# A fused graph layer on one core: VectorE's one-hots one slot earlier, the edge bounds moved into the front, v read out between its steps

## The chip, the cores and the metric

The kernel is one program on one core of a Trainium2 chip. Five engines run their own instruction lists side by side and meet at semaphores: TensorE (PE, matrix products), VectorE (DVE), ScalarE (ACT), GpSimd (POOL) and SyncE (SP), which here only starts transfers. What counts is the device time of one execution in microseconds (us). Three executions of the kernel before took 641.96, 638.0 and 640.42 us, median 640.42 us. The profiled execution took 640.75 us.

## The reference, cut to what matters

1250 rows of 512 numbers and 20,000 edges, sorted by destination. `xn` is the normalised input.

```python
# graph part: mean over incoming edges, then a 512x512 product
agg = segment_sum(xn[src], dst) / max(deg, 1)
gnn = xn + alpha * (agg @ W.T + b)
# attention part: 8 heads of 64, features by a 64x256 matrix
qkv = layernorm(xn) @ Wqkv + bqkv            # q, k, v
q_ = exp(q @ Pmat - max);  k_ = exp(k @ Pmat - max)
attn = (q_ @ (k_.T @ v)) / (q_ @ (sum(k_) + 1e-6))
y = xn + attn @ Wproj + bproj
mix = y + gelu(layernorm(y) @ W1 + b1) @ W2 + b2
x = x + gnn + mix
# experts: each row goes through one of 8 matrices, chosen by its first number
out = x + layernorm(x) @ W_expert[bin(layernorm(x)[:, 0])]
```

## The kernel before, in words

The rows are cut into ten tiles of 125 (index `t` or `u`), in three groups of 4, 4 and 2 tiles (index `j` or `n` in the front). Precision is kept by splitting each fp32 matrix into a high and a low part, so a product is three products (`split_product`, L1300).

**The front** (to about 69 us). VectorE turns the edge lists into columns (L912, L913), adds up the two bias rows (L917), then normalises the three groups (statistics L889 to L892, `first_variances`; rows L936, `first_rows`; GpSimd makes the reciprocal roots between them, L601). TensorE transposes the rows; ScalarE writes them as `hTh` and `hTf` (L747, L749); VectorE subtracts to get the low parts `hTl` (L948) and the low halves of the rows for the graph part, `x16` (L952), both in `low_rows(j)`. SyncE writes `x16` to memory as `x_rows`. Then VectorE computes the bounds, that is, which stretch of the edge list each tile of destinations needs: five operations on `rrow` [10, 160] (L973 to L979) and eleven small ones (L982 to L994), then the low parts of the two bias rows (L998), and two small row vectors (L1001, L1003).

**The v stage.** TensorE computes ten tiles of v with `split_product`. A tile goes into one of four work banks of the accumulator; the bank is free for the fifth tile when VectorE has read the first one out with the bias added (L1061). That read waits for the row of zeros to have been stored in memory and for `bias_rows`, because `brow` lies where v goes.

**The graph part** is woven into everything from the last v tile to the end of attention. It has 30 pieces, three for each tile of destinations. For a piece, GpSimd gathers 6 x 125 rows of `x_rows` by index into one half of `ring` (L620 copies the indices, L625 starts each of 6 gathers); VectorE builds six one-hot matrices `oh` [125, 6 x 125] in one operation (L1018, in `mask_piece`, called by `masks`); TensorE multiplies and adds up (L1341, L1343, in `sum_piece`). `ring` and `oh` have two halves, used in turn, so GpSimd and VectorE may start on piece k once TensorE has used piece k - 2 (`used_half`). The table `PIECE_AT` says in which slot of the program each piece stands: `("v", 9)`, `("qk", p, j)` in a block of queries and keys, `("it", p, t)` in the attention of a pair of heads, and so on. All engines walk through the same slots in the same order.

**The blocks of queries and keys.** For each of four pairs of heads (`p`), six groups (`j` 0 to 5: three groups of rows, q and k in turn) are computed: TensorE does 12 products (L1300) and then the slot's graph work; ScalarE copies one half out (L788) and VectorE the other half (L1098, in `qk_rest`), after ScalarE. `qk_rest` begins each slot `j` with `masks(("qk", p, j))` and then waits for ScalarE. Groups 0 and 1 of the next pair stand at the end of the attention of a pair, groups 2 to 5 after it.

Of the kernel before, what the change touches and what calls it, by code (L numbers as in the profile page):

```python
# [14 lines left out]
F32 = mybir.dt.float32  # L15
# [42 lines left out]
def build(nc, x, src, dst, alpha, gW, gb, Wqkv, bqkv, Pm, Wp, bp, W1, b1, W2, b2, g1, be1, g2, be2, FW, out):  # L58
# [139 lines left out]
    def at(name, shape, dtype, offset):  # L198
        return nc.alloc_sbuf_tensor_at(name, shape, dtype, offset=offset)
# [35 lines left out]
    gws = at("gws", [128, C, D], F32, o_e)  # L235
    brow = at("brow", [1, 3, D], F32, o_v + QUART)
    bhi = at("bhi", [1, 2, D], F32R, o_v + QUART + 3 * D * 4)
    gwT = at("gwT", [128, C, D], F32, o_g)
# [135 lines left out]
    with ExitStack() as ctx:  # L374
# [83 lines left out]
        def read_out(ins, key):  # L458

            ins.then_inc(bank_read[plan.order[key][1]], 1)  # L460

        def evacuated(eng, key):

            _, bank, before = plan.order[key]
            eng.wait_ge(bank_read[bank], before + 1)
# [3 lines left out]
        def _(sp):  # L469
# [17 lines left out]
            for j, row in enumerate((gb, b2, bp)):  # L487
                sp.dma_start(brow[0:1, j, :], row.unsqueeze(0)).then_inc(ld["bias"], 16)
            load_x(1)
# [78 lines left out]
        def _(gp):  # L568
# [41 lines left out]
            gp.wait_ge(bounds_ready, 1)  # L610
            gp.wait_ge(ld["x16_out"], 32 * 3)
            filled(gp, ("hT", C - 1, 2))

# [88 lines left out]
        def _(sc):  # L702
# [50 lines left out]
            sc.wait_ge(pads_set, 3)  # L753
            nc.scalar.copy(bhi[:, :, :], brow[0:1, 1:3, :]).then_inc(bias_high, 1)
            for j in range(2):
                nc.scalar.copy(bhl[64 * j:64 * j + 1, :], brow[0:1, 1 + j, :]).then_inc(bias_high, 1)
            sc.wait_ge(ld["wv"], 16)
# [120 lines left out]
        def _(ve):  # L878
# [8 lines left out]
            def statistics(rows, g):  # L887
# [3 lines left out]
                for t in tiles(g):  # L891
# [21 lines left out]
            read_out(nc.vector.tensor_copy(icol[0:T, 0:ET].rearrange("p (a b) -> p a b", b=ROW), cols[:, 1]),  # L913
                     "edge_cols")
            ve.wait_ge(ld["bias"], 16 * 4)
            nc.vector.tensor_scalar(alc[:, 1:2], alc[:, 0:1], 1.0 / XS, None, ALU.mult).then_inc(alpha_ready, 1)
# [40 lines left out]
            first_variances(0)  # L957
            first_rows(0)
            bank = filled(ve, "params")
            read_out(nc.vector.tensor_copy(prmc[:, :], bank[:, 0:32]), "params")  # L960
            for g in range(1, 3):
                ve.wait_ge(ld_x[g], 32)
                first_variances(g)
            for g in range(1, 3):
                first_rows(g)
            ve.wait_ge(wv_high, 1)
            nc.vector.tensor_tensor(wvl[:, :, :], wvs[:, :, :], wvh[:, :, :].bitcast(F32),
                                    ALU.subtract).then_inc(wv_split, 1)
            for j in range(3):
                low_rows(j)  # L970

            bank = filled(ve, "edge_range")
            nc.vector.tensor_scalar(rrow[:, 0, :], bank[0:NT, 0:ET], t0[:, 1:2], None, ALU.is_lt)  # L973
            read_out(nc.vector.tensor_scalar(rrow[:, 1, :], bank[0:NT, ET:2 * ET], t0[:, 0:1], None, ALU.is_ge),
                     "edge_range")
            evacuated(ve, "edge_range")
            link(nc.vector.tensor_tensor(rrow[:, 2, :], rrow[:, 0, :], rrow[:, 1, :], ALU.mult))
            nc.vector.tensor_tensor(rrow[:, 3, :], rrow[:, 2, :], order[:, 0].rearrange("t b a -> t (b a)"), ALU.mult)
            link(nc.vector.tensor_tensor(rrow[:, 4, :], rrow[:, 2, :], order[:, 1].rearrange("t b a -> t (b a)"),  # L979
                                         ALU.mult))  # L980

            nc.vector.reduce_max(rsm[:, 0:1], rrow[:, 3, :], AX)  # L982
# [10 lines left out]
            nc.vector.tensor_scalar(bounds[:, 0:1], rsm[:, 5:6], -1.0, float(ETP), ALU.mult, ALU.add)  # L993
            nc.vector.tensor_scalar(bounds[:, 1:2], rsm[:, 4:5], 1.0 - PIECES, None, ALU.add).then_inc(bounds_ready, 1)  # L994

            for j in range(2):
                ve.wait_ge(bias_high, 3)
                low = nc.vector.tensor_tensor(bhl[64 * j + 32:64 * j + 33, :], brow[0:1, 1 + j, :],  # L998
                                              bhi[0:1, j, :].bitcast(F32), ALU.subtract)
            low.then_inc(bias_rows, 1)  # L1000
# [52 lines left out]

            ve.wait_ge(bias_rows, 1)
            ve.wait_ge(rows_out["zero"], 32)
            ve.wait_ge(ld["bvb"], 16)
            nc.vector.memset(v65[:, :, :, DH:DH + 1], 1.0)
            for t in range(NT):
                masks(("v", t))
                bank = filled(ve, ("v", t))  # L1060
                read_out(nc.vector.tensor_tensor(v65[:, t, :, 0:DH],  # L1061
                                                 bank[0:T, :].rearrange("p (h e) -> p h e", e=DH),
                                                 bvb[:, :].rearrange("p (h e) -> p h e", e=DH), ALU.add), ("v", t))
                gnn_rows(("v", t))
                if t >= NT - C:
                    c = t - (NT - C)
                    ve.wait_ge(wqk_high, c + 1)
                    nc.vector.tensor_tensor(wqkl[:, c, :], wqk[:, c, :], wqkh[:, c, :].bitcast(F32),
                                            ALU.subtract).then_inc(wqk_split, 1)
# [17 lines left out]

            def qk_rest(p, js):

                for j in js:  # L1090
                    n, w = qk_groups[j]
                    c0, cn = CH[n]
                    masks(("qk", p, j))
                    ve.wait_ge(q_high, p * len(qk_groups) + j + 1)
                    bank = filled(ve, ("qk", p, n, w))
                    for i in range(2):
                        r, o = slice(DH * i, DH * i + DH), slice(DH * (1 - i), DH * (1 - i) + DH)
                        ins = nc.vector.scalar_tensor_tensor(  # L1098
                            out=qkT[w][o, i, c0:c0 + cn], in0=bank[r, 0:cn], scalar=bqkc[r, w * C + p:w * C + p + 1],
                            in1=qkT[w][r, i, c0:c0 + cn].bitcast(F32), op0=ALU.add, op1=ALU.subtract)  # L1100
                    read_out(ins, ("qk", p, n, w))
                    gnn_rows(("qk", p, j))

            qk_rest(0, range(6))
            for p in range(PAIRS):
                for t in range(NT):
                    masks(("it", p, t))
                    for w, name in enumerate(("kf", "qf")):
# [17 lines left out]
                if p < PAIRS - 1:  # L1126
                    qk_rest(p + 1, range(2))
                masks(("it", p, NT))
                if p:
# [7 lines left out]
                if p < PAIRS - 1:  # L1137
                    qk_rest(p + 1, range(2, 6))

# [440 lines left out]
```

## Time and profile before

| | before |
|---|---|
| median of 3 executions | 640.42 us |
| profiled execution | 640.75 us |
| its span on the core | 638.9 us |
| PE busy | 568.7 us, 89% |
| DVE busy | 307.9 us, 48% |
| ACT busy | 204.8 us, 32% |
| POOL busy | 247.0 us, 39% |
| mean granted clock of PE | 0.958 |

The span is the time from the first to the last instruction of the profiled execution; the 1.85 us above it are start and end. Busy shares are averages over stages.
### The profile page before, as it was taken

What the parts mean: (1) busy time and instruction counts of PE and PEld (TensorE: products, weight loads), DVE (VectorE), ACT (ScalarE), POOL (GpSimd) and SP (SyncE); (2) the same over time, 40 slices, a digit from 0 to 9 for tenths busy, and PEclk for the clock granted to TensorE, in tenths of its full rate; (3) what the DMA queues carried; (4) which work ended last, traced back from release to release, by engine and by line L of the source; (5) the groups of instructions that cost most, each with busy time, mean ns of one, the idle gap of its engine ahead of it and who ended that gap; (6) DMA issues with size and microseconds to landing.
All of it is one profiled execution on the core that took longest, in us unless ns stands there. A gap on an engine that the chain in (4) does not pass through costs nothing. (4 is left out here: it accounts for less than half of the span.)

```text
span 638.9 us, 8861 instructions
## 1 busy us (share of the span) xinstructions
PE 568.7 (89%) x3200; PEld 443.6 (69%) x3200; DVE 307.9 (48%) x586; ACT 204.8 (32%) x382; POOL 247.0 (39%) x312
## 2 busy tenths in 40 slices
PE   2679999999999988999989999999999999619994
PEld 1558677867787866887768688777888889514441
DVE  5983536643645344553545363576934615240111
ACT  2961134532433322333233420348311412201110
POOL 3306364655565654565646450011001001033772
PEclk9688999999999998999999999999999999957998
DMA  8477255564656664565679830008100072783651
GB/s 235 158 240 203 80 149 156 172 173 140 177 171 167 174 176 111 149 188 150 171 233 298 284 103 17 0 1 270 24 1 0 5 256 65 262 305 114 195 190 48
DMA packets 35946, 96.04 MB, mean 150 GB/s; under 512 B 5166, under 2 KB 5406, under 8 KB 35778
## 3 DMA queue, kind: packets, MB, share of 16 engines
q0 software_dynamic: 17520, 56.58, 30.2%
q1 hardware_dynamic: 18383, 38.89, 19.3%
q8 instruction: 27, 0.44, 0.3%
q14 instruction: 16, 0.13, 0.1%
HBM read 82.64 MB, written 13.65 MB: 151 GB/s over the span
## 5 line engine op out<-in xcount | busy, mean ns | idle before, releaser
L625 POOL DMA_INDIRECT ring<-x_rows,idx x180 | 179.3, 996 | 69.6 <-issue 45.7
L1341 PE MATMUL bank<-ring,oh 125*125 125x512 f16 x360 | 93.8, 398 | 13.8 <-DVE oh L1018 12.3
L811 ACT ACTIVATE ering<-bank,nmax 125x256 f32<-125x256 f32 x160 | 62.9, 475 | 101.0 <-PE bank L1292 45.1
L1114 DVE TENSOR_REDUCE nmax<-bank 125x2 f32<-125x512 f32 x80 | 51.4, 685 | 45.0 <-PE bank L1292 44.9
L659 POOL TENSOR_SCALAR tmp<-mv 125x4 f32<-125x4 f32 (+1 forms) x6 | 1.5, 248 | 165.7 <-DVE mv L892 108.8
L1341 PEld LDWEIGHTS bank<-ring,oh 125*125 125x125 f16 x360 | 36.4, 139 | 33.0 <-DVE oh L1018 15.7
L1292 PE MATMUL bank<-fw,yT 128*128 x104 | 48.4, 611 | 0.5 <-issue 0.5
L620 POOL COPY idx<-icol 128x6 int32 x30 | 5.6, 188 | 98.7 <-PE bank L1343 76.9
L1414 PE MATMUL bank<-v,ering 125*128 125x65 f32 x320 | 41.9, 274 | 0.7 <-ACT ering L811 0.7
L1414 PEld LDWEIGHTS bank<-v,ering 125*128 125x128 f32 x320 | 39.0, 192 | 1.1 <-issue 1.0
L1292 PE MATMUL bank<-kv,eqT 128*125 128x65 f32 x320 | 38.7, 268 | 0.0
L1292 PEld LDWEIGHTS bank<-kv,eqT 128*125 128x125 f32 x320 | 37.8, 188 | 0.6 <-issue 0.5
L1098 DVE SCALAR_TENSOR_TENSOR qT<-bank,prmc,qT 64x500 fp32r<-64x500 f32 (+1 forms) x24 | 15.6, 650 | 46.2 <-ACT qT L788 45.9
L860 ACT ACTIVATE gf<-bank,prmc 128x500 f32<-128x500 f32 (+1 forms) x24 | 14.5, 610 | 71.0 <-PE bank L1300 71.0
L1292 PE MATMUL bank<-gwT,aggT 128*125 128x512 f32 x80 | 36.4, 597 | 0.5 <-ACT aggT L720 0.5
L1085 DVE COPY eqT<-bank 128x500 f32<-128x500 f32 x40 | 27.1, 676 | 19.1 <-PE bank L1308 19.1
L1300 PE MATMUL bank<-hTh,wqkh 128*128 128x500 f32 (+1 forms) x96 | 35.6, 370 | 0.0
L1343 PEld LDWEIGHTS bank<-one,oh 125*125 125x125 f16 x180 | 24.9, 138 | 14.8 <-issue 0.8
L1278 DVE TENSOR_TENSOR res<-bank,res 128x512 f32<-128x512 f32 x13 | 9.0, 692 | 53.3 <-PE bank L1292 53.3
L1292 PEld LDWEIGHTS bank<-fw,yT 128*128 128x128 f32 x104 | 19.5, 197 | 21.2 <-issue 21.2
L1300 PE MATMUL bank<-hTl,wqkh 128*128 128x500 f32 (+1 forms) x96 | 33.9, 353 | 0.0
L1300 PE MATMUL bank<-h2h,w1h 128*128 128x500 f32 (+1 forms) x96 | 33.8, 352 | 0.0
(224 smaller groups left out, 1238.0 us busy)
## 6 DMA issues: line engine op xcount, KB each, us to landing
fw<-in_L_ffn_W SPq DMA_DIRECT2D x3, 1024.0 KB, 7.6
fw<-in_L_ffn_W SPq DMA_DIRECT2D x1, 3072.0 KB, 16.6
ring<-x_rows,idx POOLq DMA_INDIRECT x180, 3.7
gst<-in_x SPq DMA_DIRECT2D x10, 224.0 KB
acc_kept<-gst SPq DMA_DIRECT2D x10, 224.0 KB
acc<-acc_kept SPq DMA_DIRECT2D x1, 2240.0 KB
wqk<-in_L_mix_Wqkv SPq DMA_DIRECT2D x1, 2048.0 KB, 10.0
w1s<-in_L_mix_W SPq DMA_DIRECT2D x1, 2048.0 KB, 27.1
```

The costliest lines, as they stand in the source:

```text
L625: gp.indirect_dma_start(out=ring[:, b, :].bitcast(F32), out_offset=None, in_=d_x16, in_offset=bass.IndirectOffsetOnAxis(ap=idx[:, b:b + 1] ...
L811: e = nc.scalar.activation(ering[:, 2 * (t % 2) + w, i * NF:(i + 1) * NF], bank[0:T, i * NF:(i + 1) * NF], ACT.Exp, bias=nmax[:, g % 4, i: ...
L860: read_out(nc.scalar.activation(gf[:, m, 0:cn], bank[:, 0:cn], ACT.Gelu, bias=b1c[:, m:m + 1]), ("up", n, m))
L1085: read_out(nc.vector.tensor_copy(eqT[:, :, t * T:(t + 1) * T], bank[:, 0:2 * FC * T].rearrange("p (f t) -> p f t", t=T)), ("qT", p, t))
L1098: ins = nc.vector.scalar_tensor_tensor(out=qkT[w][o, i, c0:c0 + cn], in0=bank[r, 0:cn], scalar=bqkc[r, w * C + p:w * C + p + 1], in1=qkT[w ...
L1114: nc.vector.tensor_reduce(out=nmax[:, g % 4, :], in_=bank[0:T, :].rearrange("p (i f) -> p i f", i=2), op=ALU.max, axis=AX, negate=True).th ...
L1278: read_out(nc.vector.tensor_tensor(res[:, s, :], bank[:, :], res[:, s, :], ALU.add), ("ffn", s))
L1292: ins = nc.tensor.matmul(out_, a, b, start=(n == 0), stop=(n == len(pairs) - 1))
L1300: ins = nc.tensor.matmul(out_, a, b, start=(start and i + j == 0), stop=(stop and 3 * i + j == n - 1))
L1341: nc.tensor.matmul(P[AGG][0:T, :], oh[:, b, :], ring[0:T, b, k * D:(k + 1) * D], start=opens and k == 0, stop=False, skip_group_check=True)
L1343: ins = nc.tensor.matmul(P[DEG][0:T, 0:1], oh[:, b, :], one16[:, 0:1], start=opens, stop=False, skip_group_check=True)
L1414: ins = nc.tensor.matmul(P[bank_][:, a * (DH + 1):(a + 1) * (DH + 1)], ering[:, 2 * (t % 2), a * 128:(a + 1) * 128], v65[:, t, 2 * p + i, ...
```

## The change

- The five `rrow` operations go to a place right after the edge columns, before the bias rows. The eleven small ones go between `first_variances(0)` and `first_rows(0)`.
- In `low_rows` order, VectorE reads out v tiles 0 and 1 after `low_rows(1)`, and v tile 2 after `low_rows(2)`. Tiles 3 to 9 stay in their slots. The wait for the stored row of zeros is gone.
- `brow` moves from the place of v to a place at the end of `ring` and `oh`, which is free in the front, and has its third row on partition 64. So the read-outs of v need not wait for it, but GpSimd waits for `bias_rows` before its first gather.
- The high part of the bias rows is no longer written twice by ScalarE: `bhi` is gone.
- `qk_rest` makes the one-hots of slot `j + 1` before it waits in slot `j`. The last slot of a call makes those of the slot that follows the call.

```diff
-    brow = at("brow", [1, 3, D], F32, o_v + QUART)
-    bhi = at("bhi", [1, 2, D], F32R, o_v + QUART + 3 * D * 4)
+    brow = at("brow", [65, 3, D], F32, o_x + ROWS)
...
             gp.wait_ge(bounds_ready, 1)
             gp.wait_ge(ld["x16_out"], 32 * 3)
+            gp.wait_ge(bias_rows, 1)
...
-            nc.scalar.copy(bhi[:, :, :], brow[0:1, 1:3, :]).then_inc(bias_high, 1)
...
+            def v_rows(t):
+                bank = filled(ve, ("v", t))
+                read_out(nc.vector.tensor_tensor(v65[:, t, :, 0:DH], ...
+
+            low_rows(0)
+            low_rows(1)
+            ve.wait_ge(ld["bvb"], 16)
+            nc.vector.memset(v65[:, :, :, DH:DH + 1], 1.0)
+            v_rows(0)
+            v_rows(1)
+            low_rows(2)
+            v_rows(2)
+            ve.wait_ge(bias_high, 2)
...
-            ve.wait_ge(bias_rows, 1)
-            ve.wait_ge(rows_out["zero"], 32)
...
             for t in range(NT):
                 masks(("v", t))
-                bank = filled(ve, ("v", t))
...
+                if t >= 3:
+                    v_rows(t)
...
-            def qk_rest(p, js):
-
-                for j in js:
+            def qk_rest(p, js, then):
+
+                places = [("qk", p, j) for j in js] + [then]
+                masks(places[0])
+                for j, after in zip(js, places[1:]):
                     n, w = qk_groups[j]
                     c0, cn = CH[n]
-                    masks(("qk", p, j))
+                    masks(after)
                     ve.wait_ge(q_high, p * len(qk_groups) + j + 1)
...
-            qk_rest(0, range(6))
+            qk_rest(0, range(6), ("it", 0, 0))
...
                 if p < PAIRS - 1:
-                    qk_rest(p + 1, range(2))
-                masks(("it", p, NT))
+                    qk_rest(p + 1, range(2), ("it", p, NT))
...
-                    qk_rest(p + 1, range(2, 6))
+                    qk_rest(p + 1, range(2, 6), ("it", p + 1, 0))
```

VectorE's order at the end of the front before. The first rows are `low_rows(1)` and `low_rows(2)`, then come the bounds:

```order
L948 TENSOR_TENSOR hTl<-hTf,hTh 128x500 x4
L952 SCALAR_TENSOR_TENSOR x_51<-hn,r_123,x_51 125x512 x4
L948 TENSOR_TENSOR hTl<-hTf,hTh 128x250 x4
L952 SCALAR_TENSOR_TENSOR x_51<-hn,r_123,x_51 125x512 x2
L973 TENSOR_SCALAR rrow<-bank,t_145 10x160
...
L994 TENSOR_SCALAR bounds<-rsm 10x1
L998 TENSOR_TENSOR bhl<-brow,bhi 1x512 x2
L1001 SCALAR_TENSOR_TENSOR nm_125<-mv,rst 125x10
L1003 TENSOR_SCALAR r1p<-rst 125x10
L1057 MEMSET v_69 125x80
L1061 TENSOR_TENSOR v_69<-bank,bvb 125x8x64 x7
```

The same place in the changed kernel (its lines are numbered a little higher):

```order
L958 TENSOR_TENSOR hTl<-hTf,hTh 128x500 x4
L962 SCALAR_TENSOR_TENSOR x_51<-hn,r_122,x_51 125x512 x4
L1001 MEMSET v_68 125x80
L994 TENSOR_TENSOR v_68<-bank,bvb 125x8x64 x2
L958 TENSOR_TENSOR hTl<-hTf,hTh 128x250 x4
L962 SCALAR_TENSOR_TENSOR x_51<-hn,r_122,x_51 125x512 x2
L994 TENSOR_TENSOR v_68<-bank,bvb 125x8x64
L1009 TENSOR_TENSOR bhl<-brow,bhl 1x512 x2
L1012 SCALAR_TENSOR_TENSOR nm_124<-mv,rst 125x10
L1014 TENSOR_SCALAR r1p<-rst 125x10
L994 TENSOR_TENSOR v_68<-bank,bvb 125x8x64 x4
```

Three read-outs of v have come ahead, two of them before the last group's low rows, and the sixteen operations of the bounds have gone.

VectorE's order in the first block of queries and keys before, slots 0 to 3; `oh` are the one-hots of pieces 1 and 2, and `qT`, `kT` the read-outs:

```order
L1098 SCALAR_TENSOR_TENSOR qT_70<-bank,prmc,qT_70 64x500 x2
L1015 ISA
L1018 ISA
L1018 SCALAR_TENSOR_TENSOR oh<-dcol,iota 125x750
L1023 REGISTER_ALU
L1098 SCALAR_TENSOR_TENSOR kT_71<-bank,prmc,kT_71 64x500 x2
L1098 SCALAR_TENSOR_TENSOR qT_70<-bank,prmc,qT_70 64x500 x2
...
L1018 SCALAR_TENSOR_TENSOR oh<-dcol,iota 125x750
L1023 ISA
L1035 COMPARE_AND_BRANCH
L1098 SCALAR_TENSOR_TENSOR kT_71<-bank,prmc,kT_71 64x500 x2
```

And in the changed kernel:

```order
L1029 SCALAR_TENSOR_TENSOR oh<-dcol,iota 125x750
L1034 REGISTER_ALU
L1105 SCALAR_TENSOR_TENSOR qT_69<-bank,prmc,qT_69 64x500 x2
L1105 SCALAR_TENSOR_TENSOR kT_70<-bank,prmc,kT_70 64x500 x2
...
L1029 SCALAR_TENSOR_TENSOR oh<-dcol,iota 125x750
L1034 ISA
L1046 COMPARE_AND_BRANCH
L1105 SCALAR_TENSOR_TENSOR qT_69<-bank,prmc,qT_69 64x500 x2
L1105 SCALAR_TENSOR_TENSOR kT_70<-bank,prmc,kT_70 64x500 x2
```

Each `oh` has moved ahead of one read-out.

## Rows read from the trace of the kernel before

**Rows 1.** The page, busy time, share and instructions of each engine.
```profile
PE 568.7 (89%) x3200; PEld 443.6 (69%) x3200; DVE 307.9 (48%) x586; ACT 204.8 (32%) x382; POOL 247.0 (39%) x312
```

**Rows 2.** PE's waits, whole span: line, what ended them, total us, times, longest.
```profile
PE bank L1341 <- DVE oh L1018: 12.3, 9, 2.6
...
PE bank L1341 <- DMA ring<-x_rows,idx: 1.4, 2, 0.8
```

**Rows 3.** Timeline of PE, v stage: start us, length us, instruction, [idle before, releaser].
```profile
29.77 0.76 PE L1300 MATMUL bank<-wvh,hTh 128*125 128x512 f32 x1 [1.61 <-DVE hTl L948]
...
43.21 0.40 PE L1300 MATMUL bank<-wvl,hTh 128*125 128x512 f32 x1
43.45 0.39 PE L1300 MATMUL bank<-wvh,hTl 128*125 128x512 f32 x1
47.84 0.76 PE L1300 MATMUL bank<-wvh,hTh 128*125 128x512 f32 x1 [4.00 <-DVE v L1061]
48.82 0.63 PE L1300 MATMUL bank<-wvh,hTl 128*125 128x512 f32 x1
49.25 0.63 PE L1300 MATMUL bank<-wvh,hTh 128*125 128x512 f32 x1
...
68.76 0.65 PE L1341 MATMUL bank<-ring,oh 125*125 125x512 f16 x2
```

**Rows 4.** Windows: stretch, its length, busy times (instructions), granted clock, DMA share, GB/s.
```profile
48.50:52.50 4.00, 4.00 (x11) 3.10 (x10) 0.98 (x2) 0.00 (x0) 3.05 (x4) 0.50 0.74 219
...
240.60:243.80 3.20, 3.20 (x11) 1.87 (x10) 0.70 (x2) 0.00 (x0) 0.00 (x0) 0.50 0.15 59
```

**Rows 5.** Timeline of DVE, beginning of the front.
```profile
8.43 0.15 DVE L916 TENSOR_SCALAR alc<-alc 128x1 f32<-128x1 f32 x1 [1.57 <-DMA brow<-in_L_mix_bproj]
...
13.54 0.16 DVE L933 SCALAR_TENSOR_TENSOR nm<-mv,rst 125x4 f32<-125x4 f32 x1 [1.23 <-POOL rst L601]
...
22.95 0.36 DVE L941 TENSOR_TENSOR r<-tmp,rst 125x4 f32<-125x4 f32 x1
```

**Rows 6.** Timeline of DVE, end of the front.
```profile
37.73 1.41 DVE L948 TENSOR_TENSOR hTl<-hTf,hTh 128x250 fp32r<-128x250 f32 x4
...
40.37 0.37 DVE L973 TENSOR_SCALAR rrow<-bank,t 10x160 f32<-10x160 f32 x1
...
41.99 0.31 DVE L982 TENSOR_REDUCE rsm<-rrow 10x1 f32<-10x160 f32 x1
...
44.03 1.38 DVE L998 TENSOR_TENSOR bhl<-brow,bhi 1x512 fp32r<-1x512 f32 x2
...
47.03 0.66 DVE L1061 TENSOR_TENSOR v<-bank,bvb 125x512 f32<-125x512 f32 x1 [1.33 <-DMA residual_rows<-bhl]
```

**Rows 7.** Timeline of PE, four of its nine waits for one-hots.
```profile
78.71 0.65 PE L1341 MATMUL bank<-ring,oh 125*125 125x512 f16 x2 [1.28 <-DVE oh L1018]
...
240.37 1.01 PE L1341 MATMUL bank<-ring,oh 125*125 125x512 f16 x2 [2.56 <-DVE oh L1018]
...
330.57 0.65 PE L1341 MATMUL bank<-ring,oh 125*125 125x512 f16 x2 [2.08 <-DVE oh L1018]
...
374.91 0.65 PE L1341 MATMUL bank<-ring,oh 125*125 125x512 f16 x2 [0.72 <-DVE oh L1018]
```

**Rows 8.** Timeline of DVE, read-outs ahead of two one-hots, and their idle time.
```profile
76.19 1.49 DVE L1098 SCALAR_TENSOR_TENSOR qT<-bank,prmc,qT 64x500 fp32r<-64x500 f32 x2 [5.57 <-ACT qT L788]
77.72 0.94 DVE L1018 SCALAR_TENSOR_TENSOR oh<-dcol,iota 125x750 f16<-125x750 f16 x1
...
237.85 1.49 DVE L1098 SCALAR_TENSOR_TENSOR kT<-bank,prmc,kT 64x500 fp32r<-64x500 f32 x2 [1.22 <-ACT kT L788]
```

**Rows 9.** Timeline of POOL: start of the gathers; last gather of piece 0.
```profile
45.92 0.19 POOL L620 COPY idx<-icol 128x6 int32 x1 [21.82 <-DMA x_rows<-x]
...
53.57 0.94 POOL L625 DMA_INDIRECT ring<-x_rows,idx  x1 [0.30 <-issue]
```

**Rows 10.** The instructions of `ring`: its gathers' time from issue to landing, whole span.
```profile
DMA to landing us min/median/max: 3.2/3.7/12.0
```

More of the change, by code:

```diff
@@ L235, in build @@
     gws = at("gws", [128, C, D], F32, o_e)
-    brow = at("brow", [1, 3, D], F32, o_v + QUART)
-    bhi = at("bhi", [1, 2, D], F32R, o_v + QUART + 3 * D * 4)
+    brow = at("brow", [65, 3, D], F32, o_x + ROWS)
+    assert o_x + ROWS + 3 * D * 4 <= o_idx
     gwT = at("gwT", [128, C, D], F32, o_g)
@@ L487, in _ @@
             for j, row in enumerate((gb, b2, bp)):
-                sp.dma_start(brow[0:1, j, :], row.unsqueeze(0)).then_inc(ld["bias"], 16)
+                part = 64 * (j // 2)
+                sp.dma_start(brow[part:part + 1, j, :], row.unsqueeze(0)).then_inc(ld["bias"], 16)
             load_x(1)
@@ L753, in _ @@
             sc.wait_ge(pads_set, 3)
-            nc.scalar.copy(bhi[:, :, :], brow[0:1, 1:3, :]).then_inc(bias_high, 1)
             for j in range(2):
-                nc.scalar.copy(bhl[64 * j:64 * j + 1, :], brow[0:1, 1 + j, :]).then_inc(bias_high, 1)
+                nc.scalar.copy(bhl[64 * j:64 * j + 1, :], brow[64 * j:64 * j + 1, 1 + j, :]).then_inc(bias_high, 1)
             sc.wait_ge(ld["wv"], 16)
@@ L914, in _ @@
                      "edge_cols")
+            bank = filled(ve, "edge_range")
+            nc.vector.tensor_scalar(rrow[:, 0, :], bank[0:NT, 0:ET], t0[:, 1:2], None, ALU.is_lt)
+            read_out(nc.vector.tensor_scalar(rrow[:, 1, :], bank[0:NT, ET:2 * ET], t0[:, 0:1], None, ALU.is_ge),
+                     "edge_range")
+            evacuated(ve, "edge_range")
+            link(nc.vector.tensor_tensor(rrow[:, 2, :], rrow[:, 0, :], rrow[:, 1, :], ALU.mult))
+            nc.vector.tensor_tensor(rrow[:, 3, :], rrow[:, 2, :], order[:, 0].rearrange("t b a -> t (b a)"), ALU.mult)
+            link(nc.vector.tensor_tensor(rrow[:, 4, :], rrow[:, 2, :], order[:, 1].rearrange("t b a -> t (b a)"),
+                                         ALU.mult))
             ve.wait_ge(ld["bias"], 16 * 4)
@@ L957, in _ @@
             first_variances(0)
[L958 to L980, printed above, removed]
             nc.vector.reduce_max(rsm[:, 0:1], rrow[:, 3, :], AX)
@@ L994, in _ @@
             nc.vector.tensor_scalar(bounds[:, 1:2], rsm[:, 4:5], 1.0 - PIECES, None, ALU.add).then_inc(bounds_ready, 1)
+            first_rows(0)
+            bank = filled(ve, "params")
+            read_out(nc.vector.tensor_copy(prmc[:, :], bank[:, 0:32]), "params")
+            for g in range(1, 3):
+                ve.wait_ge(ld_x[g], 32)
+                first_variances(g)
+            for g in range(1, 3):
+                first_rows(g)
+            ve.wait_ge(wv_high, 1)
+            nc.vector.tensor_tensor(wvl[:, :, :], wvs[:, :, :], wvh[:, :, :].bitcast(F32),
+                                    ALU.subtract).then_inc(wv_split, 1)
+            def v_rows(t):
+                bank = filled(ve, ("v", t))
+                read_out(nc.vector.tensor_tensor(v65[:, t, :, 0:DH],
+                                                 bank[0:T, :].rearrange("p (h e) -> p h e", e=DH),
+                                                 bvb[:, :].rearrange("p (h e) -> p h e", e=DH), ALU.add), ("v", t))
+            low_rows(0)
[7 more added lines that the diff above has]
+            ve.wait_ge(bias_high, 2)
             for j in range(2):
-                ve.wait_ge(bias_high, 3)
-                low = nc.vector.tensor_tensor(bhl[64 * j + 32:64 * j + 33, :], brow[0:1, 1 + j, :],
-                                              bhi[0:1, j, :].bitcast(F32), ALU.subtract)
+                r = slice(64 * j, 64 * j + 1)
+                low = nc.vector.tensor_tensor(bhl[64 * j + 32:64 * j + 33, :], brow[r, 1 + j, :],
+                                              bhl[r, :].bitcast(F32), ALU.subtract)
             low.then_inc(bias_rows, 1)
@@ L1052, in gnn_rows @@
                     nc.vector.reciprocal(degc[:, u % 2, 1:2], degc[:, u % 2, 0:1]).then_inc(degree_ready, 1)
-            ve.wait_ge(bias_rows, 1)
-            ve.wait_ge(rows_out["zero"], 32)
-            ve.wait_ge(ld["bvb"], 16)
-            nc.vector.memset(v65[:, :, :, DH:DH + 1], 1.0)
             for t in range(NT):
                 masks(("v", t))
-                bank = filled(ve, ("v", t))
-                read_out(nc.vector.tensor_tensor(v65[:, t, :, 0:DH],
-                                                 bank[0:T, :].rearrange("p (h e) -> p h e", e=DH),
-                                                 bvb[:, :].rearrange("p (h e) -> p h e", e=DH), ALU.add), ("v", t))
+                if t >= 3:
+                    v_rows(t)
                 gnn_rows(("v", t))
@@ L1102, in qk_rest @@
                     gnn_rows(("qk", p, j))
-            qk_rest(0, range(6))
+            qk_rest(0, range(6), ("it", 0, 0))
             for p in range(PAIRS):
                 for t in range(NT):
-                    masks(("it", p, t))
+                    if t:
+                        masks(("it", p, t))
                     for w, name in enumerate(("kf", "qf")):
@@ L1126, in _ @@
                 if p < PAIRS - 1:
-                    qk_rest(p + 1, range(2))
-                masks(("it", p, NT))
+                    qk_rest(p + 1, range(2), ("it", p, NT))
+                else:
+                    masks(("it", p, NT))
                 if p:
```

## The prediction

> **What bounds the kernel now.** I read the page first. PE is busy for 568.7 of 638.9 us, with DVE, ACT and POOL at or under half [rows 1]. So time comes back only where PE stands still or runs at its lower clock, and the question for each part of the change is which of PE's pauses it takes away. The list of PE's waits gives the two that it touches. Nine waits for one-hots come to 12.3 us [rows 2], and one wait of 4.00 us in the v stage ends when DVE reads out a tile of v [rows 3]. The timelines then say what DVE did just before each of them, and the windows say at which clock PE ran. The gathers matter as a possible next bound: PE waits only 1.4 us for them in the whole span [rows 2].
>
> **The v stage.** PE ends its fourth tile at 43.84 (43.45 + 0.39) and stands until 47.84, because the fifth needs the bank of the first [rows 3]. The first product of v was at 29.77 [rows 3], so the first tile had been there for long; DVE was at the last low rows from 37.73, at the bounds from 40.37, at the bias rows from 44.03, and then 1.33 us at the wait for the stored zeros [rows 6]. When PE goes on it runs at the lower clock: the window 48.5 to 52.5 has 0.50 [rows 4]. One product then begins every 0.43 us (48.82 to 49.25) and not every 0.24 us (43.21 to 43.45) [rows 3].
>
> After the change DVE reads tiles 0 and 1 after `low_rows(1)`, while PE is at tile 2 or 3. Tile 2 is read after the last low rows, and tile 3 after the bias rows. The low rows of the second group then end at 37.73 + 1.3 (below), a read-out takes 0.66 and the last low rows 2.64 (37.73 to 40.37) [rows 6]. So DVE has read tiles 0 and 1 by about 41, tile 2 by 44, and tile 3, after another 1.5 us of bias rows, by 46.5. PE wants these banks at about 45, 48, 51 and 53. So the pause of 4.00 us goes. The lower clock that followed it goes with it: some 4.8 us (47.84 to about 52.6) in which products took 0.43 and not 0.24, so 4.8 x 0.19 / 0.43 = 2.1 us. **Together -6.1 us.** If the clock nevertheless falls somewhere in this stretch, the 2.1 us stay; if it rises earlier in the first tiles than it did, up to about 1 us more comes, an estimate from the same two spacings.
>
> **What the moved bounds cost ahead of it.** Here DVE sets the pace: what it does later, the transposes, the `hTh` rows and the first tile of v do later. The five `rrow` operations take 41.99 - 40.37 = 1.62 us [rows 6]. They go into DVE's idle 1.57 us before 8.43 [rows 5], but the small product that feeds them ends only inside that gap. The bounds for this are 0.05 and 1.62; I take 0.5, nearer the covered end, since most of the gap is still to come when the product ends. The eleven small ones take 44.03 - 41.99 = 2.04 us [rows 6], and go into the 1.23 us in which DVE waits for GpSimd's roots before 13.54 [rows 5]: +0.8. **Together +1.3 us.**
>
> A row and a rule bear on this place. A two-input operation of DVE on [125, 4] took 0.16 us at 13.54 and 0.36 us at 22.95 [rows 5], so something there can hold it for 0.2 us. The Trainium skill (SBUF — State Buffer, the section on SBUF's two separate sides) says that DVE and GpSimd share a port pair as an exclusive lock, which a DVE operation with two SBUF inputs needs against a GpSimd operation that reads SBUF, and that the loser blocks for the whole of it. By that rule the bounds now stand beside GpSimd's roots and would be held, and the front would be later by a further 0.2 to 1 us, an estimate; the sum would be about 0.6 us worse. The 0.16 us at 13.54 were already spent beside the second of the roots, so I add nothing.
>
> **Masks in the blocks.** Before, DVE makes a one-hot after the read-out of the slot before, which itself waits for ACT: at 76.19 the read-out begins after 5.57 us of idle time, at 77.72 the one-hot, and PE stands 1.28 us until 78.71 [rows 7, 8]. Moved ahead of that read-out, the 0.94 us fall into the idle time. Of PE's nine waits, eight are in slots of a block or in the first slot after it; the ninth, 0.72 us at 374.91, is elsewhere and stays [rows 7]. Gain: 12.3 - 0.7 = **-11.6 us**. Where it is tightest, the idle time that takes the one-hot is 1.22 us, before 237.85 [rows 8]. The half of `oh` is always free by then, since piece k - 2 was used at least a slot before. At 240.37 the pause of 2.56 us was followed by the lower clock, 0.50 from 240.6 to 243.8 [rows 4, 7]; without the pause half of these 3.2 us comes back: **-1.6 us**.
>
> **Gathers.** GpSimd's first gather was released at 45.92 by the landing of `x_rows` [rows 9]. The last rows of `x16` now come later by 1.3 us of front and 1.4 us of two read-outs of 0.66 and a small memset: +2.7. The added wait for `bias_rows` ends near 45.5, ahead of that landing (48.6), so it costs nothing. Piece 0's last gather is issued by 53.57 + 0.94 + 2.7 = 57.2 [rows 9], lands 3.7 us later [rows 10] at 60.9, and PE wants it at 68.76 - 4.8 = 64.0 [rows 3]. If landing took the longest of the trace, 12.0 us [rows 10], the last would be there at 69.2. PE uses the six in turn, some 0.5 us each, so it would lose up to 2.7 us. I take 0, by the median, since the two reads of `x` that run beside are small. After the slot of 330.57 come the loads of `Wp`, `x` and `W1`, and PE's 1.4 us of waits for gathers [rows 2]. PE now comes to this place 2.08 us earlier relative to the loads, though the gather starts earlier too. Between 0 and 2.1 us are given back; **+0.7**, the lower third, because the gathers move ahead with PE.
>
> **At nothing:** ACT's dropped copy of the bias rows (ACT then waits for PE anyway); the wait for the zeros, which is counted in the pause; DVE's 0.94 us ahead of a read-out, whose bank PE wants four groups later.
>
> **The sum.** -6.1 + 1.3 - 11.6 - 1.6 + 0.7 = -17.3 us. Against the profiled execution's 640.75 us this gives 623.4; the median of 640.42 is 0.3 lower, so I say 623.
>
> **Rivals.**
> - *The gathers become the bound* after the front and near 350 us. For it: they start 2.7 us later while PE comes 4.8 us earlier, and landing can take 12.0 us [rows 10]. Against it: 3.1 us of margin at the usual landing. It would take back 2.7 us at piece 0 and 1.4 us more after the slot of 330: 4 us, so 627. Chance 0.15.
> - *The v stage gains little*: the pause only moves, to the next bank or to the low rows of the last group (needed by tile 8, ready at about 43), and the clock stays low after it. Then -11.6 - 1.6 + 1.3 + 0.7 = -11.2: 629. The order of DVE speaks against it. Chance 0.09.
> - *The one-hots don't come earlier in fact*, because DVE is held in front of them by a half in use or by the loop's branches. Then only the front counts, -4.8: 636. Chance 0.03.
> - *Slower: PE keeps the lower clock through v.* Ten tiles of 12 products and one set of transposes then take their 0.43 us spacing throughout. Of the 120 products some 25 were slow before: 11 in the 4.8 us after the pause, and as an estimate about as many at the start. The other 95 products at 0.19 us more each are 18 us lost, and the transposes as an estimate 3 us. Against -13.2 + 1.3 + 0.7 - 4.0 for the rest this gives 646. It decides from about 80 more products at the lower clock. Against it: PE rose within 5 us of going on at 47.84, with the same products, and an unbroken stage gives it less reason to stay down. Chance 0.02.
> - *No change*, by terms that cancel: 0.01 beside the tail of the others.
>
> My forecast has 0.70. **The range.** Its own: run to run the median moves by some 1 us, the front by 1 us either way, the give-back by 1.4: 620.5 to 626. Taking in the gathers and the beginning of the v rival, 619.5 to 628 holds 8 in 10. About 1% (6.4 us) is what a measurement of this kernel tells from no change. Faster by more: all cases up to 634, 0.94. Within: the third rival and no change, 0.04. Slower: 0.02.
>
> **What would show it.** In the new profile: PE's wait in L1300 for v is gone, and the granted clock stays at 1.0 from the first tiles of v to past 244. PE's waits for one-hots fall from nine to one, 12.3 to under 1.5 us. The eleven small operations stand at about 13 us and the first product of v starts near 31. The first gather starts at 48 to 49, and PE's waits for `ring` stay under 3 us. The first piece begins near 64 and not at 68.76. I would be wrong if PE waits for `ring` at pieces 0 to 2, if DVE's read-outs now hold PE's banks, or if the clock falls at a new place.

## The result, and the profile after

The change makes the kernel faster: 619.36 us median of four executions (618.49 to 620.03) against 641.19 us for the kernel before beside it. The ratio is 0.9654, with a 95% interval of 0.9623 to 0.9684. The range on record began at 619.5, so the time lies 0.14 us outside it, and the gain is 21.8 us where 17.3 were forecast. The profiled execution took 619.47 us, with a span of 617.7 us against 638.9. In a later group of runs the changed kernel took 619.89 us (618.67 to 623.36, six executions), so the distance to the range is smaller than what two groups differ by.

The page of the changed kernel, busy time of each engine. PE's busy time is 7.4 us less than in [rows 1], although it does the same work: less of it ran at the lower clock (mean granted clock 0.970, 0.958 before).

```profile
PE 561.3 (91%) x3200; PEld 440.2 (71%) x3200; DVE 307.7 (50%) x586; ACT 203.6 (33%) x381; POOL 248.0 (40%) x312
```

The list of PE's waits in the changed kernel. The two rows that the change aimed at are gone, the one-hots [rows 2] and the tile of v [rows 3]: not one of the nine waits for one-hots is left. New is a wait for ScalarE, two times with 1.2 us the longest. The wait for `hTl` is the one before the first product of v, 1.6 us before.

```profile
PE bank L1309 <- DVE hTl L958: 2.4, 1, 2.4
PE bank L1301 <- ACT ering L812: 1.6, 2, 1.2
PE bank L1350 <- DMA ring<-x_rows,idx: 0.7, 1, 0.7
```

Where the 21.2 us of span came from can be read by milestones, because PE starts each of the 30 pieces of the graph part at a place that both timelines show.

| stretch | before, us | after, us | difference | forecast |
|---|---|---|---|---|
| to piece 0 | 68.76 | 62.61 | -6.15 | -4.8 |
| piece 0 to 25 | 271.03 | 256.17 | -14.86 | -13.2 |
| piece 25 to 27 (the loads) | 25.06 | 24.21 | -0.85 | +0.7 |
| piece 27 to 28 | 10.06 | 10.61 | +0.55 | 0 |
| piece 28 to the end | 263.99 | 264.10 | +0.1 | 0 |

Timeline of PE in the changed kernel: its first product of v, the first of the fifth tile, and its first piece. They answer to 29.77, 47.84 and 68.76 in [rows 3]; between them there is no pause at all.

```profile
31.11 0.47 PE L1309 MATMUL bank<-wvh,hTh 128*125 128x512 f32 x1 [2.42 <-DVE hTl L958]
...
44.03 0.39 PE L1309 MATMUL bank<-wvh,hTh 128*125 128x512 f32 x1
...
62.61 0.65 PE L1350 MATMUL bank<-ring,oh 125*125 125x512 f16 x2
```

Windows of the same stretch: only the first has the lower clock, 0.50, where before there were two such stretches in the v stage, from its start to 35.7 and from the pause to 52.8. The low stretch among the first tiles is against the forecast, which had 1.0 from there on. It is not there in every execution: the last line is the same window in a second profile of the changed kernel (`after_again` below).

```profile
31.60:34.80 3.20, 3.20 (x9) 2.41 (x9) 3.20 (x6) 3.20 (x6) 0.00 (x0) 0.50 1.02 416
35.00:62.00 27.00, 27.00 (x126) 21.67 (x126) 18.08 (x31) 12.25 (x20) 10.60 (x12) 1.00 0.68 206
```
```profile
31.60:34.80 3.20, 3.19 (x14) 2.62 (x15) 2.91 (x5) 3.20 (x7) 0.00 (x0) 1.00 1.02 418
```

Timeline of DVE in the changed kernel. The small operations of the bounds stand between 12.96 and 14.89, and the read-outs of v tiles 0, 1, 2 and 3 begin at 39.11, 39.70, 42.93 and 45.52. They end at 39.78, 40.38, 43.62 and 46.21; the forecast had them done by 41, 41, 44 and 46.5.

```profile
12.96 0.30 DVE L968 TENSOR_REDUCE rsm<-rrow 10x1 f32<-10x160 f32 x1
...
14.57 0.15 DVE L978 TENSOR_TENSOR rsm<-rsm 10x1 f32<-10x1 f32 x1
...
14.89 0.14 DVE L943 SCALAR_TENSOR_TENSOR nm<-mv,rst 125x4 f32<-125x4 f32 x1
...
39.11 0.67 DVE L994 TENSOR_TENSOR v<-bank,bvb 125x512 f32<-125x512 f32 x1
...
39.70 0.68 DVE L994 TENSOR_TENSOR v<-bank,bvb 125x512 f32<-125x512 f32 x1
...
42.93 0.69 DVE L994 TENSOR_TENSOR v<-bank,bvb 125x512 f32<-125x512 f32 x1
...
45.52 0.69 DVE L994 TENSOR_TENSOR v<-bank,bvb 125x512 f32<-125x512 f32 x1 [0.20 <-DVE r1p L1014]
```

Timeline of POOL: the first gather is released at 47.23, where it was 45.92 [rows 9] and 48.6 was expected. The row names a product of v as the releaser, for which GpSimd does not wait in the program; that it was the landing of `x_rows`, as before, is likely but not shown.

```profile
47.23 0.19 POOL L622 COPY idx<-icol 128x6 int32 x1 [21.80 <-PE bank L1309]
```

### The profile page after: what moved, and what is told of

The parts are those of the page before. It is cut to its first block, busy times and chain, and to the rows that moved or that the text cites. A ratio compares the mean times of both kernels' runs of the same rounds, so it can differ in the third digit from the quotient of the medians.

```text
span 617.7 us, 8861 instructions
## 1 busy us (share of the span) xinstructions
PE 561.3 (91%) x3200; PEld 440.2 (71%) x3200; DVE 307.7 (50%) x586; ACT 203.6 (33%) x381; POOL 248.0 (40%) x312
## 4 chain that ended last, share of the span: by engine, by line
PE 52%; DMA 3%; issue 3%; DVE 2%; POOL 1%; ACT 1%; POOLq 0%; DVEq 0%; SPq 0%; ACTq 0%
PE bank L1309 24%; PE bank L1301 16%; PE bank L1350 5%; PE bank L1317 3%; PE bank L1423 2%; DMA ring<-x_rows,idx 2%; DMA ys<-y_rows,token 1%; POOL ring L627 1%; PE bank L1489 0%; DMA y_rows<-hn 0%; PE bank L1505 0%; DVE attl L1158 0%; ACT hn L707 0%; DVE x L1178 0%; ACT ering L812 0%
## 5 line engine op out<-in xcount | busy, mean ns | idle before, releaser
L1350 PE MATMUL bank<-ring,oh 125*125 125x512 f16 x360 | 91.6, 392 | 0.8 <-DMA ring<-x_rows,idx 0.7
L1350 PEld LDWEIGHTS bank<-ring,oh 125*125 125x125 f16 x360 | 36.5, 137 | 17.3 <-issue 2.9
L622 POOL COPY idx<-icol 128x6 int32 x30 | 7.1, 236 | 74.2 <-PE bank L1352 52.4
```

The costliest lines, as they stand in the source:

```text
L1350: nc.tensor.matmul(P[AGG][0:T, :], oh[:, b, :], ring[0:T, b, k * D:(k + 1) * D], start=opens and k == 0, stop=False, skip_group_check=True)
```

## Experiments

Each kernel ran beside the kernel before. Times are medians; the kernel before had 641.6 us in the first group, 640.76 in the second and 641.32 in the third.

### The two halves of the change

**Front kept, one-hots in their own slots.**

```diff
-            def qk_rest(p, js, then):
...
-                masks(places[0])
-                for j, after in zip(js, places[1:]):
+            def qk_rest(p, js):
+
+                for j in js:
                     n, w = qk_groups[j]
                     c0, cn = CH[n]
-                    masks(after)
+                    masks(("qk", p, j))
```

> The changed kernel with the one-hots of the blocks back in their own slots; its front is kept. Theory A (a removed wait gives back more than its listed idle time, since PE also starts anew after it): the eight steps between the pieces of the two traces come to 14.9 us, so 619.4 + 14.9 = 634.3. Theory B (a wait is worth its listed idle time, as I predicted, 11.6 us and 1.6 us of clock): 632.6. Both: PE's list shows eight or nine waits for one-hots, some 12 us. On the clock: if the pause of 2.6 us at piece 16 is what lowered it, 0.50 is seen again for a few us after piece 16 begins; if that was chance, not.

634.64 us, ratio 0.9885 (0.9825 to 0.9945). The median is that of theory A (634.3), but luck had a part: the profiled execution, 637.12 us, is the slowest of the four, and the lower clock came back twice in it. From piece 0 to 25 it takes 17.9 us longer than the changed kernel. Pieces 16 and 24 took 5.91 and 4.75 us where 3.1 is usual, and from their starts to the next pieces 4.75 us more went by in all than in the changed kernel. The other 13.2 us compare with 11.58 us of listed waits. So the listed time is too small for what the waits cost, by 1.6 us over eight waits.

PE's waits in this kernel, its pause before piece 24, and two windows at the lower clock:

```profile
PE bank L1346 <- DVE oh L1029: 12.3, 9, 2.6
```
```profile
325.82 1.11 PE L1346 MATMUL bank<-ring,oh 125*125 125x512 f16 x2 [2.08 <-DVE oh L1029]
```
```profile
234.30:240.50 6.20, 6.20 (x20) 3.84 (x21) 0.87 (x2) 0.00 (x0) 0.17 (x1) 0.50 0.09 33
326.00:329.00 3.00, 3.00 (x10) 1.80 (x10) 1.08 (x2) 2.18 (x5) 0.00 (x0) 0.50 1.04 330
```

**Only the one-hots ahead.** The kernel before, with the new `qk_rest` and its calls and nothing else of the change.

```diff
-            def qk_rest(p, js):
+            def qk_rest(p, js, then):
...
-                    masks(("qk", p, j))
+                    masks(after)
```

> The kernel before with nothing but the one-hots one slot ahead. Theory A: 641.2 - 14.9 = 626.3, and perhaps 0.5 us less from the stretch with the weight loads. Theory B: 641.2 - 13.2 = 628.0. PE's wait of 4.0 us in the v stage stays and the lower clock after it; the first piece begins at 68.8.

626.35 us, ratio 0.9780 (0.9716 to 0.9843). The four executions lie between 625.38 and 629.38, so their times alone don't decide between 626.3 and 628.0; the milestones do. Piece 0 stands at 68.62 as before, and from piece 0 to 25 it takes 256.13 us against 271.03: 14.9 us, theory A's number. All eight steps are shortened by the same amounts, to 0.03 us, as in the changed kernel. The pause in the v stage is longer than before, although PE's clock was not low ahead of it. Timeline of PE:

```profile
37.07 0.49 PE L1304 MATMUL bank<-wvh,hTh 128*125 128x512 f32 x1 [1.50 <-ACT hTf L749]
...
47.87 0.76 PE L1304 MATMUL bank<-wvh,hTh 128*125 128x512 f32 x1 [4.97 <-DVE v L1061]
```

PE was quicker through the first tiles and then stood 4.97 us, until the same moment, 47.87, as in [rows 3]. Before the change DVE alone set that moment, so the clock ahead of it was worth nothing. After the change, when PE no longer waits there, it can count. This kernel has the front of the kernel before, and yet its first tiles ran at the full clock. So the long low stretch among the first tiles of the kernel before was not owed to its program.

**Why a wait is worth more than its listed time.** End of a group of queries and start of piece 1, timeline of PE in the kernel before:

```profile
77.05 0.39 PE L1300 MATMUL bank<-hTh,wqkl 128*128 128x500 f32 x1
```

And in the changed kernel:

```profile
70.89 0.39 PE L1309 MATMUL bank<-hTh,wqkl 128*128 128x500 f32 x1
71.11 0.59 PE L1350 MATMUL bank<-ring,oh 125*125 125x512 f16 x2
```

Without a wait the piece begins 0.22 us after the last product began. With the wait it begins at 78.71, which is 1.66 after: 1.44 us are lost. The list counts only from the modelled end of the last product (77.05 + 0.39) and says 1.28 [rows 7]. A few hundredths more go into the first pair of the piece (0.65 and not 0.59). For each of the eight waits the step is longer by 0.14 to 0.21 us than the list says, 1.4 us together, and the steps between the others give the last 0.2. That is the 1.6 us by which the term of the one-hots was too small.

### The parts of the front

**Bounds late, read-outs early.** The sixteen operations leave their two early places (those removals are not printed) and come behind the read-out of tile 2.

```diff
...
             v_rows(2)
+            bank = filled(ve, "edge_range")
+            nc.vector.tensor_scalar(rrow[:, 0, :], ...
...
+            nc.vector.tensor_scalar(bounds[:, 1:2], ...).then_inc(bounds_ready, 1)
             ve.wait_ge(bias_high, 2)
```

> The changed kernel with the sixteen operations of the bounds after the read-out of v tile 2, none in the early front. Theory C (early in the front VectorE sets the pace, and the moved bounds cost 1.3 us there; the v stage needs only the early read-outs): the first product of v begins at 29.8 and not at 31.1, no wait for a bank of v, 618.1 us. Rival D (the bounds must be early, or tile 3 is read too late, or the gathers start too late): PE waits for a bank near 50, or for ring at pieces 0 to 2; 619.4 to 623. First gather: at 47 to 49 in both.

619.37 us, ratio 0.9658 (0.9598 to 0.9719): no different from the changed kernel, and 1.3 us above what theory C gave. Its mechanism holds and its time does not. The first product of v begins 1.0 us earlier, and no bank of v is waited for:

```profile
30.11 0.46 PE L1309 MATMUL bank<-wvh,hTh 128*125 128x512 f32 x1 [1.61 <-DVE hTl L949]
...
37.52 0.49 PE L1309 MATMUL bank<-wvh,hTh 128*125 128x512 f32 x1 [1.63 <-ACT hTf L751]
```

Piece 0 begins at 61.79, which is 0.8 earlier, and at piece 26 0.5 of it goes into a longer wait for `ring` (1.22 us, not 0.74). The wait for ScalarE at piece 28 is 0.4 shorter. The rest goes after the experts' ordering, where this execution took 79.05 us and the changed kernel's 78.27; over all thirteen profiles that last part takes 77.6 to 79.2 us, with no order that follows the edits. The bounds need not be early for the gain.

**Read-outs late, bounds early.**

```diff
             low_rows(1)
-            ve.wait_ge(ld["bvb"], 16)
-            nc.vector.memset(v65[:, :, :, DH:DH + 1], 1.0)
-            v_rows(0)
-            v_rows(1)
             low_rows(2)
-            v_rows(2)
...
-                if t >= 3:
-                    v_rows(t)
+                v_rows(t)
```

> The changed kernel with the bounds in the front, but v tiles 0 to 2 read out in their slots, after all low rows and the bias rows. Theory E (with the bounds gone and no wait for the stored zeros, VectorE comes to tile 0 at about 43, about when PE wants its bank, so either move alone is enough): PE waits 0 to 0.7 us, 619.0 to 620.2 us. Rival F (the read-outs ahead of the last low rows are what took the pause away): a wait of 2 to 4 us and a lower clock after it, 622 to 625 us.

620.35 us, ratio 0.9673 (0.9615 to 0.9730), a little above the range of theory E. PE waits 0.36 us, within its 0 to 0.7. Timelines of DVE, which comes to tile 0 at 43.55, and of PE:

```profile
43.55 0.67 DVE L994 TENSOR_TENSOR v<-bank,bvb 125x512 f32<-125x512 f32 x1 [0.28 <-DVE r1p L1009]
```
```profile
38.18 0.49 PE L1305 MATMUL bank<-wvh,hTh 128*125 128x512 f32 x1 [1.50 <-ACT hTf L751]
...
44.36 0.47 PE L1305 MATMUL bank<-wvh,hTh 128*125 128x512 f32 x1 [0.36 <-DVE v L994]
```

Rival F falls: with the bounds early, the early read-outs aren't needed to take the pause away.

**Both late.** The two edits together, with only the place of the bias rows and the dropped wait for the zeros left of the front.

```diff
             low_rows(2)
-            v_rows(2)
+            bank = filled(ve, "edge_range")
...
             ve.wait_ge(bias_high, 2)
...
-                if t >= 3:
-                    v_rows(t)
+                v_rows(t)
```

> The changed kernel with both moves of the front undone: bounds after all low rows, read-outs of v in their slots. The place of the bias rows and the dropped wait for the stored zeros are kept. If the two moves are interchangeable but one of them is needed, PE pauses for the read-out of tile 0 again: 4.0 - 1.3 = 2.7 us or a little more where its clock was high before, and first product of v at 29.8. With the lower clock after the pause the first piece is at 67.4 (624.2 us), without it at 65.2 (622.0 us). If the dropped wait for the zeros was the whole cure, no pause and 618 to 620 us.

624.01 us, ratio 0.9743 (0.9708 to 0.9778), as expected with the lower clock (624.2), and piece 0 at 67.53 (67.4). That the numbers agree is partly luck. The pause is 3.92 us and not 2.7 "or a little more": VectorE came to tile 0 at 46.52, only 0.5 us sooner than before, though a wait of 1.33 us had been dropped, because its front ran 0.5 us later. And the lower clock after the pause lasted 3.4 us and not 6.8. Timeline and windows of PE:

```profile
47.33 0.76 PE L1305 MATMUL bank<-wvh,hTh 128*125 128x512 f32 x1 [3.92 <-DVE v L972]
```
```profile
34.00:47.00 13.00, 9.42 (x40) 6.94 (x38) 12.29 (x35) 9.45 (x16) 0.02 (x1) 1.00 0.72 232
47.40:50.20 2.80, 2.80 (x7) 2.21 (x8) 1.58 (x3) 0.00 (x0) 1.79 (x2) 0.50 0.73 200
```

So either move alone cures the pause (0.36 us of it are left with the bounds alone), and with neither of them it stays. DVE had to come to tile 0 some 3 us sooner (43.55 and not 46.52), and for the pause it does not matter which of the two is taken from ahead of it. The cheaper one is the early read-out: piece 0 begins at 61.79 with it alone and at 63.04 with the early bounds alone.

### The stretch with the loads

**The store of tile 7 first.**

```diff
             before = [u for u in range(NT) if PRODUCT_AT[u][0] in ("it", "qk") and PRODUCT_AT[u][1] < PAIRS - 1]
+            before.append(len(before))
```

> The changed kernel with the store of tile 7 of the graph part, and the load that follows it, queued ahead of the loads of Wp, x and W1. Theory G (the new 1.18 us of PE's wait for ScalarE at piece 28, and its 9.5 us for a load of x, come from that store queued behind W1): both waits go, PE is 0.5 to 1.2 us earlier from piece 28 on, 618.3 to 618.9 us. Rival H (ScalarE is late for other reasons): 619.4 us, the 1.2 us stay.

618.62 us, ratio 0.9649 (0.9616 to 0.9681). From piece 0 to the end of the experts' ordering (the last milestone, 539.39 in the changed kernel) it takes 475.3 us against 476.8. Its piece 0 was 0.5 us later, which hides a part of that in the time. Both waits of theory G are gone, and so is the wait for `ring`: piece 26 takes 3.16 us where it took 4.06. Timelines of the changed kernel, SP, then ACT, then PE:

```profile
313.95 0.98 SPq L532 DMA_DIRECT2D w1s<-in_L_mix_W  x1
314.98 12.45 SPq L473 DMA_DIRECT2D acc_kept<-gst  x2
346.21 0.76 SPq L473 DMA_DIRECT2D gst<-in_x  x2
```
```profile
349.37 0.72 ACT L727 ACTIVATE gst<-gst,r1p 125x512 f32<-125x512 f32 x1 [9.53 <-DMA gst<-in_x]
```
```profile
331.25 0.65 PE L1350 MATMUL bank<-ring,oh 125*125 125x512 f16 x2 [0.74 <-DMA ring<-x_rows,idx]
...
350.88 0.39 PE L1301 MATMUL bank<-pmh,qT 128*125 128x256 f32 x1 [1.18 <-ACT ering L812]
```

The store of tile 7 stands in SP's queue behind `w1s` and takes 12.45 us to issue. The load for tile 9 waits for its landing until 346.21, ScalarE waits 9.53 us for that load with its exponentials queued behind it, and PE waits for those. The last gather for piece 26, issued at 320.09, took 11.1 us to land (3.7 is the median of the trace), which is PE's wait of 0.74. With the store first, timeline of SP:

```profile
308.79 0.75 SPq L473 DMA_DIRECT2D acc_kept<-gst  x2
312.32 0.76 SPq L473 DMA_DIRECT2D gst<-in_x  x2
```

**W1 later as well.** The load of W1 waits until TensorE has filled the k features of tile 6 of the last pair, at 336.5; the early store is kept.

```diff
+            filled(sp, ("kf", PAIRS - 1, 6))
             sp.dma_start(w1s[:, :].rearrange("p (c n) -> p c n", n=M),
```

> As keep_first, and the load of W1 is issued only when TensorE has filled the k features of tile 6 of the last pair, so that the gathers of pieces 26 and 27 don't share the engines with it. Theory I (the longer piece 26 and PE's wait for ring there are that sharing): piece 26 takes 3.05 us as the others do and not 4.06, no wait for ring, 1.7 us less than keep_first: about 617. Rival J (the gathers compete with x and Wp as much): piece 26 takes 3.5 us or more. If W1 then comes too late for its split in the projection, a new wait of PE there takes more than all of it.

620.03 us, ratio 0.9680 (0.9649 to 0.9711). Theory I falls as far as this run can test it: piece 26 takes 3.16 us, exactly as in keep_first with W1 still early (issued at 319.27). So with the store first, sharing with W1 costs nothing there. W1 late in the changed kernel, without the early store, was not run. Its span, 617.5 us, is that of keep_first (617.6). Why its median is 1.4 us above keep_first's is not explained by the two traces.

**Best, and what it is made of.** w1_late with the late bounds, and then the same without the later W1, beside the changed kernel once more.

> w1_late with the bounds after the read-out of v tile 2 as in bounds_late. If the two gains add, 0.7 us (the first piece was at 61.8 and not 62.6) less than w1_late: about 616.3 us. If the later bounds make the gathers late, it is no better than w1_late.

> The changed kernel once more, to compare with the next two on one chip: 619.4 us, within 0.8.

> keep_first and bounds_late together, W1 where it was. Theory K (the early store of tile 7 alone cures the stretch of pieces 26 to 28, and the late bounds give back some 0.8 us of the front): as best, 616.7 us, 2.5 us under the changed kernel. Rival L (the later W1 has a share in best): 617.5 us or more, and piece 26 longer than 3.2 us.

> best once more: 616.7 us, and 2.3 to 3 us under the changed kernel on the same chip. If the 3 us between it and w1_late were luck of the runs, it comes out nearer 618.

best took 616.74 us (ratio 0.9621). In the last group the changed kernel took 619.89 us, keep_bounds 617.26 (616.99 to 617.61) and best 618.02 (616.78 to 620.52). The second run of best misses its 616.7: it is 1.9 us under the changed kernel and not 2.3 to 3, so part of the first result was luck of the runs. Theory K holds: no share of the late W1 shows, and keep_bounds, with piece 0 at 61.56 and piece 26 at 3.16 us, is 2.6 us under the changed kernel and the steadiest of all. It is the version to keep.

The profile of the changed kernel in this group, an execution of 622.45 us, shows what the wait for `ring` can cost. The last gather took 12.5 us to land. PE stood 2.10 us for it and then ran at the lower clock for all of the window after it; from piece 26 to 27 it took 18.63 us where the first profile of the same kernel took 15.03:

```profile
333.11 0.64 PE L1350 MATMUL bank<-ring,oh 125*125 125x512 f16 x2 [2.10 <-DMA ring<-x_rows,idx]
```
```profile
334.30:340.50 6.20, 6.20 (x32) 6.20 (x31) 2.26 (x5) 3.59 (x7) 4.38 (x5) 0.50 1.02 388
```

## Why the prediction was wrong, and where it was right

The two main mechanisms were those forecast, with their sign and their place; the path of the loads was not. The sum was 4 us short. Three parts of it fell short by 4.55 us, and one that stood at nothing gave 0.55 back.

- **The pause in the v stage, -4.0: right.** It is gone, DVE's order is the one worked out, and the read-outs end at most 1.2 us before the forecast. It was worth 4.15 us, 0.15 more than listed, as with the one-hots: by the usual spacing the fifth tile could have begun 0.24 us after 43.45, and it began at 47.84. But I credited the order of the read-outs, and either move would have done (bounds_late, reads_late, both_late).
- **The moved bounds, +1.3: right in sign, and in size in this trace.** 31.11 - 29.77 = 1.34. Over all profiles they cost about 1.0: v begins at 30.90 to 31.63 in the six profiles that have them early, and at 30.04 to 30.80 in the five with the new front and the bounds late. The other 0.3 is not explained. The harm that the Trainium skill's rule would do here (SBUF — State Buffer, SBUF's two separate sides) does not show: the two-input operation at 14.57 took 0.15 us, as at the end of the front before, beside GpSimd's roots from 13.21 to 15.25. Where such an operation is held, in both kernels, is beside GpSimd's cast of `pms`: the operation of 0.36 us began at 22.95 before and at 24.28 now, and the cast of 0.39 us at 22.90 and at 24.23, so both end together; clear of it, at 26.28, its smaller fellow [125, 2] took 0.16.
- **The first four tiles of v, taken over from the trace: 1.0 us too long.** This step, and not the pause, is where most of the 1.35 us lie by which the front's gain was too small in the sum. I let the first product of v and the end of the fourth tile move by the same 1.3 us, so these tiles kept their 13.9 us (29.77 to 43.69). They took 12.9 (31.11 to 44.03). The low stretch among them was 5.9 us long before and 3.4 now. I had this as "up to about 1 us more" and left it out of the sum. The runs give no sign that it follows the edits. masks_only, with the old front, has no such stretch. Of the nine profiles with the new front in which PE does not wait before the fifth tile, eight took 12.9 to 13.1 us over these tiles, and best_again, with the lower clock from 23.1 to 36.8, took 13.95. Before, DVE set the end of the pause, so the slow tiles cost nothing and the trace did not show that they were unusual. Nor does a full clock help further: in after_again, reads_late and bounds_late, PE then waits 1.5 to 1.6 us for ScalarE's `hTf`.
- **The clock after the pause, -2.1: right, 2.3 measured.** From the fifth tile to piece 0 PE takes 18.58 us where it took 20.92.
- **The one-hots, -11.6: mis-sized, by 1.6 us.** The step "nine waits, 12.3 us" took the list's idle time as the price. A wait costs 0.14 to 0.21 us more, as shown above on 77.05 and 70.89. The 1.6 us of clock at piece 16 were right in size (4.77 us became 3.11).
- **The loads, +0.7: the path not as forecast, and the size left open.** In the first profile PE gained 0.85 us from piece 25 to 27, outside the 0 to 2.1 us that I gave, and this is 1.55 us of the miss. In the second profile of the same kernel it lost 2.75 (27.81 us against 25.06). Five other kernels with the loads in this order took 24.15 to 24.84 us (24.57 for masks_as_before, whose one-hots are as before). So a small gain is usual and a long loss possible, by how long the last gather of piece 26 takes to land (11.1 us in one, 12.5 in the other). I reasoned only that PE comes earlier to a place that the loads hold. With a store and a load taken ahead of `Wp` and `x`, PE no longer waits for `ring` there, in any of the five profiles that have it (keep_first and after). Whether that works by the later start of the big loads or by the order in the queue was not separated.
- **From piece 27 to 28, at nothing: +0.55 us.** The ninth one-hot's wait, 0.72 us, is gone, but 1.18 us of waiting for ScalarE, which waits for tile 9's rows, has come in its place. I had not followed SP's queue past the loads. keep_first shows both: the 1.18 us go, and the old 0.72 us wait for the one-hot is back.

1.35 (front) + 1.65 (one-hots) + 1.55 (loads) - 0.55 is 4.0 us, the whole miss. Only the 1.65 us and some 0.4 us of the front (the pause and the clock after it) come back in every profile; the loads' part differs by 3.6 us between two profiles of one kernel. The range ran only 3.5 us below the forecast, and of these terms only the clock had a price on that side in the text. Of the rivals none came true. The gathers began 1.3 us later, and PE waited for them 0.7 us in one profile and 2.1 in the other.

## What to carry to other kernels

Where nothing else holds TensorE at the same place, a removed wait gave back more than the list says: here 0.14 to 0.21 us for each, and the clock where it had fallen after it. A stretch that ends at a wait for another engine can hide how slow it ran; before its length is carried over, look at a second profile. When an engine is late by some microseconds, find everything ahead of the late step, since here either of two parts of the right size cured it, and take the part that is cheapest elsewhere. After a stretch has been tightened, look at the transfer queue: here a small store behind large loads held back the load after it, ScalarE and TensorE in turn.

## What the runs showed of the hardware that I had not expected

- A pause of about the same length may or may not be followed by the lower clock. The pause of 2.08 us before piece 24 was followed by 1.0 in the kernel before and by 0.50 in masks_as_before. Both pauses of 2.56 us before piece 16 were followed by 0.50, for 3.4 us in one and 6.8 us in the other.
- The lower clock also came where PE had stood only 0.63 us (before 232.08) and 0.17 us (before 233.81). The window of best_again, around piece 17, which has no wait of its own:

```profile
235.00:238.00 3.00, 3.00 (x12) 1.99 (x11) 1.19 (x2) 1.56 (x4) 2.03 (x3) 0.50 0.66 172
```

  It cost 1.3 us at piece 17 (4.48 us and not 3.19) and 0.1 ahead of it. With piece 0 coming 1.7 us later (63.34 and not 61.62), after a low stretch from 23.1 to 36.8 where the first profile had it from 30.8 to 34.2, it is why the two profiles of this kernel differ by 3.1 us.
- The store of one tile, 250 KB in two transfers, took 12.45 us to issue behind 5.6 MB of loads on one queue, and 0.75 us ahead of them.
